# A gated delta rule on one core: the issue order of four engines rearranged within a step

## The edit

Only the four order lists change; all items, their operands and their semaphore waits are the same. An item that ends in .0 or .1 is one half (or, for the convolution items, .1 to .3 is one tap) of an operation, and without a number it is all of them. On TensorE, KK.0 now stands between the halves of ks, KK.1 and D.1 after q and around qs.0, the projections v0, v1, z0 and z1 stand between other levels of the inverse, and s, F and N are issued by halves. VectorE, ScalarE and GpSimd get lists to go with it, in which VectorE's taps stand one by one.

```diff
--- before.py
+++ after.py
@@ -1084,16 +1084,17 @@
 
 
     ORDER = {engine: [item.split() for item in order.replace("\n", " ").split("|")] for engine, order in dict(
-        tensor="""i D.0|c ks.0|i KK.0|p q|c ks.1|c qs.0|i D.1|i KK.1|p k|c qs.1|c dl.0|i E|i P0|p v0|i T0|c o.0|i P1|
-            c dl.1|i T1|i P2|c o.1|i T2|c s|p v1|i P3|c gt.0|i T3|c out.0|i P4|p sum|c gt.1|i T4|p z0|i TR0|
-            i P5|p kt|c out.1|i T5|p z1|i TR1|i F|p kc|p vt0|p vt1|i N""",
-        vector="""c ks.0|i KK.0|i B.0|c ks.1|p qc.1|p qc.2|i KK.1|i B.1|c qs.0|p qc.3|p kc_.1|i S|p qg|i V0|i P0|
-            c dl.0|p kc_.2|c qs.1|p kc_.3|i P1|i V1|c o.0|c dl.1|p kg|i V2|i P2|c o.1|p v0c|c s.0|c ga.0|p v0g|
-            i V3|i P3|c s.1|c ga.1|p v1c|i V4|i P4|p v1g|c out.0|p sum|i P5|p z0|p kt|p z1|i F|c out.1|i N""",
-        scalar="""i D.0|p q|p q0|i D.1|p k|p k0|p qt|p v0|i T0|p sqq|p kt_|p v00|i T1|c osq|i T2|p v0t|p v1|p W1|
-            c gt.0|p v10|i T3|p W0|p v1t|i T4|c gt.1|p z0|i TR0|p sqk|i T5|p z1|i TR1|p kc|p vt0|p vt1""",
-        gpsimd="""i D0.0|p q|i EB.0|i D0.1|i BH.0|i EB.1|p k|i BH.1|i BL.0|c ss.0|p v0|c d2.0|i PT.0|c ss.1|c d2.1|
-            c oz.0|p v1|c ro|c oz.1|p W1|p sum|p W0|i BL.1|p rk|i PT.1""").items()}
+        tensor="""i D.0|c ks.0|i KK.0|c ks.1|p q|i KK.1|c qs.0|i D.1|p k|c dl.0|c qs.1|c o.0|i E|p v0|i P0|c dl.1|
+            i T0|i P1|c o.1|i T1|c s.0|i P2|p v1|i T2|c s.1|i P3|c gt.0|i T3|c out.0|i P4|p sum|i T4|p z0|i P5|
+            i TR0|p kt|i T5|c gt.1|p z1|i F.0|i TR1|i F.1|c out.1|p kc|p vt0|i N.0|p vt1|i N.1""",
+        vector="""c ks.0|i KK.0|c ks.1|i B.0|i KK.1|p qc.1|c qs.0|p qc.2|p qc.3|i B.1|c dl.0|p qg|c qs.1|p kc_.1|i S|
+            p kc_.2|i V0|i P0|c o.0|c dl.1|p kc_.3|i V1|i P1|p v0c.1|c o.1|p kg|i V2|p v0c.2|i P2|c s.0|c ga.0|
+            p v0c.3|i V3|i P3|p v1c.1|p v0g|p v1c.2|p v1c.3|i V4|i P4|p v1g|p sum|c out.0|c ga.1|i P5|c s.1|
+            p z0|i F.0|p kt|i F.1|p z1|i N.0|c out.1|i N.1""",
+        scalar="""i D.0|p q|p q0|i D.1|p W1|p k|p qt|p k0|p sqq|p v0|p v00|i T0|c osq.0|p kt_|i T1|c osq.1|p v1|i T2|
+            p v10|p v0t|c gt.0|i T3|p W0|p v1t|i T4|p z0|i TR0|i T5|p sqk|c gt.1|i TR1|p z1|p kc|p vt0|p vt1""",
+        gpsimd="""i D0.0|p q|p k|i EB.0|i D0.1|i BH.0|i EB.1|i BH.1|c d2.0|p v0|p v1|i PT.0|c d2.1|c ss.0|c oz.0|c ro|
+            p W1|c ss.1|c oz.1|i BL.0|p W0|i BL.1|i PT.1|p rk|p sum""").items()}
 
     def slots(engine, stage, extra, order):
         for t in range(STEPS + 2):
```

## The computation

```python
qkvz = hidden_states @ W_qkvz            # q, k, v (2 heads), z of each key head
mixed = silu(causal_conv4(q, k, v))
q, k = l2norm(q) * DK ** -0.5, l2norm(k)
g = -exp(A_log) * softplus(a + dt_bias); beta = sigmoid(b)
def step(state, inp):                    # scan over 512 tokens
    qt, kt, vt, gt, bt = inp
    state = state * exp(gt)
    pred = einsum('bhk,bhkv->bhv', kt, state)
    delta = (vt - pred) * bt
    state = state + kt[..., None] * delta[..., None, :]
    out = einsum('bhk,bhkv->bhv', qt, state)
    return state, out
core = core * rsqrt(mean(core * core) + EPS) * norm_weight * silu(z)
return core.reshape(B, S, VAL_DIM) @ W_out
...
x = x + L0_attn_a(layernorm(x)); x = x + L0_ffn(layernorm(x))
x = x + L0_attn_b(layernorm(x)); x = x + L0_ffn(layernorm(x))
```

## Where the time went without the edit

| | |
|---|---|
| time, median of 3 | 4332.53 us (4326.87 to 4335.48) |
| the profiled execution | 4328.92 us, span 4327.0 us |
| TensorE busy over the span | 3886.8 us (90%) |
| VectorE busy | 3025.7 us (70%) |
| ScalarE busy | 1904.4 us (44%) |
| GpSimd busy | 2244.8 us (52%) |

### Its profile

How to read it: one execution, slowest core, us unless ns; L and a number is a source line. 1 busy time by engine, 2 the same in 40 slices (tenths; PEclk the granted TensorE clock), 3 DMA queues, 4 the chain that set the end, 5 groups by cost and what they waited for, 6 DMA issues and landing times. The chain is left out here.

```text
span 4327.0 us, 113953 instructions
## 1 busy us (share of the span) xinstructions
PE 3886.8 (90%) x44534; PEld 3123.2 (72%) x44534; DVE 3025.7 (70%) x5291; ACT 1904.4 (44%) x4558; POOL 2244.8 (52%) x2594
## 2 busy tenths in 40 slices
PE   4798888889889889889889888799998999799998
PEld 3677777777777777777777777688886454588887
DVE  3678888877887877877877877665654444565565
ACT  2455555555555555555555554333322333333232
POOL 0566666666666666666666665444443222244442
PEclk9899999999999999999999999899998999799999
DMA  1000000000000000000000000222221000132221
GB/s 46 2 12 12 2 12 12 2 12 12 2 12 12 2 12 12 2 12 12 2 12 12 2 2 2 84 92 93 76 79 47 1 1 1 61 101 78 91 79 61
DMA packets 61295, 127.57 MB, mean 29 GB/s; under 512 B 12376, under 2 KB 17368, under 8 KB 58592
## 3 DMA queue, kind: packets, MB, share of 16 engines
q1 hardware_dynamic: 60768, 120.29, 8.6%
HBM read 117.09 MB, written 3.16 MB: 28 GB/s over the span
## 5 line engine op out<-in xcount | busy, mean ns | idle before, releaser
L1528 POOL TENSOR_TENSOR f_il<-f_a,f_ih 128x512 fp32r<-128x512 f32 x264 | 342.8, 1298 | 642.7 <-ACT f_ih L1449 642.7
L835 DVE SCALAR_TENSOR_TENSOR a_bank<-d_raw,d_tabk,a_bank 128x512 f32<-128x512 f32 x768 | 568.0, 747 | 36.1 <-ACT a_bank L738 17.9
L1487 ACT ACTIVATE f_th<-f_bank 128x512 f32<-128x512 f32 x264 | 157.8, 598 | 740.2 <-PE f_bank L228 740.1
L1570 DVE SCALAR_TENSOR_TENSOR f_a<-f_th,f_bank 128x512 f32<-128x512 f32 x264 | 181.6, 688 | 375.3 <-ACT f_th L1487 375.3
L228 PE MATMUL f_bank<-f_xh,f_guh 128*128 128x512 f32 x1024 | 406.9, 397 | 0.0
L228 PE MATMUL f_bank<-f_xl,f_guh 128*128 128x512 f32 x1024 | 404.4, 395 | 0.0
L228 PE MATMUL f_bank<-f_xh,f_gul 128*128 128x512 f32 x1024 | 403.9, 394 | 0.0
L730 ACT ACTIVATE d_raw<-a_bank 128x512 f32<-128x512 f32 x256 | 153.3, 599 | 477.4 <-PE a_bank L228 472.7
L1409 PE MATMUL f_bank<-f_dph,f_il 128*128 128x256 f32 x1024 | 289.5, 283 | 0.0
L1409 PE MATMUL f_bank<-f_dph,f_ih 128*128 128x256 f32 x1024 | 287.8, 281 | 1.7 <-POOL f_il L1528 1.7
L1409 PE MATMUL f_bank<-f_dpl,f_ih 128*128 128x256 f32 x1024 | 289.3, 282 | 0.0
(11 more groups left out here) (306 smaller groups left out, 11590.0 us busy)
## 6 DMA issues: line engine op xcount, KB each, us to landing
f_wb<-f_held SPq DMA_DIRECT2D x512, 128.0 KB, 2.9
f_gur<-in_gu SPq DMA_DIRECT2D x16, 1024.0 KB, 6.1
a_wr<-in_w SPq DMA_DIRECT2D x16, 768.0 KB, 4.3
f_dpr<-in_dp SPq DMA_DIRECT2D x16, 512.0 KB, 7.6
a_wor<-in_wout SPq DMA_DIRECT2D x16, 256.0 KB, 4.6
x<-in_x SPq DMA_DIRECT2D x1, 2048.0 KB, 8.4
f_wb<-f_held SPq DMA_DIRECT2D x8, 256.0 KB, 3.4
out_x<-x SPq DMA_DIRECT2D x1, 2048.0 KB, 7.5
```

What stands on the lines that cost most here:

```text
L835: m = nc.vector.scalar_tensor_tensor(y, raw[:, blk, :, j - 1:j - 1 + P], tap(s.par, blk, j - 1), y, ALU.mult, ALU.add)
L1487: nc.scalar.activation(th[:, u.n % 2, :], bank[u.n % 2][:, :], ACT.Tanh, scale=0.5).then_inc(M["th"].handle, 1)
L1528: nc.gpsimd.tensor_tensor(il[:, u.n % IRING, :], a3[:, u.n % 2, :], ih[:, u.n % IRING, :].bitcast(F32), ALU.subtract).then_inc(M["il"].han ...
L1570: nc.vector.scalar_tensor_tensor(a1[:, two, :], th[:, two, :], 1.0, bank[two][:, :], ALU.add, ALU.mult).then_inc(M["a1"].handle, 1)
```

## Expected

TensorE was taken to bound the reordered stretch. Per step, 1.47 us of removed waits plus perhaps 0.4 us, less 1.1 us added, gave 0.75 to 0.9 us net, 48 to 58 us over 64 steps: 4278 us, range 4215 to 4340.

## On the chip

Change in run time: -3.4%.

The kernel after takes 4184.01 us (median of 4 runs, 4181.22 to 4188.23) against 4329.97 us for the kernel before on the same chip: a ratio of 0.9657, 95% interval 0.9646 to 0.9669.

What follows compares the result with a forecast made beforehand.

Steps and rivals of the forecast that it cites:

- TensorE bounds the stretch, so its waits are what can be won: In the reordered stretch: TensorE busy 449.7 of 500 us, so at most some 4.0 us of a step are gaps.
- The terms of the sum for one step: Per step: waits of 1.47 us removed, perhaps another 0.4 us, against 1.1 us added; net 0.75 to 0.9 us.
- P0, P2 and the value transpose: TensorE's waits of 0.59, 0.54 and 0.34 us there would be filled by v0, half the state update and an N half.
- P1 got the 0.55 us that was forecast: P1 now directly follows T0 on TensorE, claimed to cost the 0.54 us that T1 and P2 cost before.
- T3's wait of 0.54 us: TensorE's wait ahead of T3 in the levels, claimed to stay much the same at 0.54 us.
- The delta product: Waits of 0.2 to 0.35 us around it and behind v1 might give another 0.4 us, by estimate.
- v1 got no wait where 0.2 us were forecast: v1 may wait for the gate of k behind the output sums on VectorE, an estimated 0.2 us.
- T5: With only TR0 and four transposes ahead, it would wait about 0.4 us for half of ScalarE's pair of copies.
- Scaling one step to 64: The net gain of one 39.59 us step, taken over 64 steps, was to give 48 to 58 us.
- The rival, VectorE's strict order holding up the chain: Convolution pieces ahead of level copies delay P, T, P: 0.7 us more a step, about 4350 us; slower had chance 0.16.

## Afterwards

### Why the prediction had the direction right and the size wrong

The kernel became 146 us faster on the same chip (4329.97 to 4184.01 us), where 54 us were forecast (4332 to 4278 us). The main cause is that TensorE, the engine that bounds the delta rule, waits less: its waits in an ordinary step (the third of a head's four) fell from eight with 3.26 us to four with 1.47 us. The forecast had this mechanism and undercounted it, and it left out a second effect, TensorE's clock.

The account, over the 63 steps from the first start of a step to the last one, which took 2541.9 us before and 2392.2 us after: at full clock a head of four steps takes 158.59 us before and 151.95 us after, and 6.64 us in 15.75 heads are 105 us. The 28 steps with a fall of the clock that the kernel before has from the third one on, and the kernel after does not, are together 44.5 us longer than steps of their kinds (first to fourth of a head) at full clock, most of them by 1.4 us each, two of them in part by longer waits. Together that is 149 of the 149.7 us. The rest of the launch took 6.1 us longer in the profiled execution after than in the one before, which no run takes apart.

- **"TensorE bounds the stretch, so its waits are what can be won": right.** Moving one projection, v0, back behind the level product P0 brought back a wait of 0.72 us and lengthened the ordinary step by 0.6 us, and the kernel took 4228.1 us: 44 us from one item.
- **The terms of the sum for one step, 0.75 to 0.9 us net, were too small; measured were 1.28 us.** The terms as given add up to 0.77 us, so the 0.9 us has none behind it. P0, P2 and the value transpose lost their waits of 0.59, 0.54 and 0.34 us as said, and P1 got the 0.55 us that was forecast. But T3's wait of 0.54 us, which was to stay, went too: VectorE's copy for T3 starts 0.5 us after the start of the P3 product (1015.65 after 1015.17 us in the timelines), where before it stood behind the gates of the output and of v0 and came 1.4 us after it (1024.40 after 1022.98 us); the rows behind this list show it. v0, gt.0 and z0 lost 0.22, 0.37 and 0.31 us. The delta product lost 0.35 us, but the first output product now waits 0.32 us. v1 got no wait where 0.2 us were forecast, and T5 got 0.29 instead of 0.4 us. Two things were missed the other way: out.0 now waits 0.31 us for ScalarE's copy, and the state update in two halves takes TensorE 2.13 us instead of 1.62 us, where the forecast had its own work unchanged.
- **Scaling one step to 64 was wrong.** The step that the forecast was read from took 39.59 us, while the mean of all is 40.35 us. Where a strand changes to a new head the kernel before loses more, and there the new order gains 2.03 us (39.08 to 37.05 us) in the second step of a head's four and 1.89 us (40.19 to 38.30 us) in the fourth. Against 1.28 us in each step these kinds are worth 24 us.
- **The clock was not in the sum: some 44 us.** In the kernel before, 512-column matmuls behind P0 started 0.43 us apart in some steps and 0.24 us apart in others. The page of before already had it: a granted clock of 0.98 in the stretch, read there as a given. It is a consequence of the waits, in part at least: with matmuls that nothing reads put in one wait of the kernel before, ahead of P0, the time at the lower level went from 119 to 82 us and the kernel's time from 4328.9 to 4316.5 us, and with four waits filled to 60 us and 4306.1 us, at ordinary steps of the same length. The filled wait took away every fall at the place behind it (10 at v0, then none), while those 30 us into a step, at z0, whose wait stayed open, went from 17 to 21. So 22 of the 44 us are shown; that the rest has the same cause is argued from the kernel after, which has 28 falls fewer with half of the waits. The new first part of a step with the old rest has most of the old waits, and in one step in four a wait of 1.50 us of its own; it has 263 us of low clock and takes 4392.6 us. The Trainium skill, in "TensorE: Matmul & The Clock Gate", section "Terms", puts the penalty at the throttled time times one less the clock's share; for the 102 us of those 28 falls that would be an estimated 51 us. The steps show 44.5 us, and the measurement decides. The same page, section "A second HAM failure mode: psum-queue depth-cycling", tells of a kernel whose short idles between groups of matmuls were enough to make the clock oscillate; this trace agrees in the main, as 22 of the 28 falls come in steps in which no wait of TensorE is longer than 0.6 us. Of the other six steps five have a wait of 1.7 us, some 24 us ahead of the fall, and one a wait of 1.5 us.
- **The rival, VectorE's strict order holding up the chain, did not come, but it names what the gain hangs on.** With TensorE's new list left as it is and VectorE given its old first items, so that it reads the state product qs.0 behind the masked products and two taps, the kernel took 4336.6 us, no faster than before: the read came 9.3 us into the step and the delta product waited 1.86 us for its bank. Conversely, with TensorE's first part as before (the state products not taken apart around the k by k product) and VectorE reading early (6.5 us into the step), the kernel took 4211.2 us, and an ordinary step 38.29 us, the same as with the whole change. So taking the state products apart on TensorE is worth nothing in an ordinary step; all that it brings, 27 us, lies in the steps at the change of a head and in the clock. Where VectorE reads late it even costs 57 us: 4336.6 us, against 4279.2 us with the old first part on both engines. The early read on VectorE is what the new order of TensorE stands on: it lets the first delta and output products come ahead of the levels, which leaves the second ones, the halves of the state update and the projections to stand between the levels.
- **The parts don't add.** The new first part with the old rest took 4392.6 us, 64 us more than the kernel before, and the new rest with the old first part on both engines 4279.2 us, 50 us less, where both together gain 146 us. The prediction summed wait by wait, which works only as long as every item that is moved still finds its input ready.

VectorE's copy for T3, after and before, from its timelines:

```profile
1015.65 0.42 DVE L900 TENSOR_TENSOR d_pp<-a_bank,ch 128x256 f16<-128x256 f32 x1
...
1024.40 0.38 DVE L900 TENSOR_TENSOR d_pp<-a_bank,ch 128x256 f16<-128x256 f32 x1
```

What stays open: why 14 of 15 steps of the fourth kind have a fall of the clock and only 14 of the 46 others, though steps of one kind have the same waits, and whether the falls that remained with four waits filled, all at z0, go when its wait is filled too.

### What to carry to other kernels

When four engines walk fixed lists, look at the list of the engine that frees the banks before that of the bounding one: VectorE's first items in their old order, with one read late, cost the whole gain here (4184 against 4337 us). The order of the bounding engine's own items in the same place gained 27 us with the early read and lost 57 us with the late one. Read the step length of every kind of step, and the mean over all, before scaling one. And take a granted clock a little below 1 as a cost that an order with fewer short waits can win back.

### What the runs showed of the hardware

Matmuls that do nothing useful can make a kernel faster: 64 times three matmuls of 512 columns in a wait took 12 us off, and the 10 falls of the clock just behind that wait went. In 22 of 28 cases the clock fell although no wait of TensorE in the step was over 0.6 us. And a float32 product of 256 columns cut in two halves, each ahead of 32 x 32 products, took TensorE 0.5 us a step more (2.13 against 1.62 us) with the same matmuls.
